# Half-height matmuls in pairs: attention scores and experts of a vision tower on row halves of the array

## The chip, the cores and the metric

One core of one Trainium2 chip runs the kernel. Time is device microseconds (us) of one execution. The median of the three timed runs of the kernel before is 523.23 us.

## The reference, cut to what matters

The input is `x` (4 batches, 64 channels, 128 time steps, 64 variables). A patch embedding turns it into 4 x 1024 tokens of 64 channels. Two residual blocks follow, each on a layer norm of its input: a state-space mixer (not touched) and the block of the change:

```python
h = _rmsnorm(x, ln1_w)                       # 4 batches, 1024 tokens, 64 channels
q = h @ wq.T   # 4 heads of 16;  k, v = h @ wk.T, h @ wv.T   # 2 heads of 16, each for 2 query heads
# rotary embedding on q and k
scores = jnp.where(causal, q @ k.T / 4, -1e30)
y = softmax(scores) @ v
x = x + y @ wo.T
flat = _rmsnorm(x, ln2_w)
weights = top 2 of 8 of softmax(flat @ router_w.T), normalised
for e in range(8):                           # 170 hidden units each
    hh = silu(flat @ w1[e].T) * (flat @ w3[e].T)
    out = out + weights[:, e:e+1] * (hh @ w2[e].T)
```

## The kernel before, in words

Every engine runs its own list, written out by hand, and counts semaphores. Attention lies between two stages of one pass over the chip: norms and the mixer ahead of it, the experts behind it.

**Operands in two parts.** Queries, keys, expert weights and tokens are held as a rounded high part and a low part (the remainder), both float32r, for which TensorE needs one pass. A product takes high x high, high x low and low x high. The score product stacks these three on the rows: `QT` and `KT` have rows 0 to 95 for them (three groups of 32, of which each head uses 16, the other 16 rows of `KT` being zero) and rows 96 to 103 for the row maxima. `QT` and `KT` have two buffers, used by batches in turn, so batches 2 and 3 are brought in by DMAs (`stack_queries`, `stack_keys`) while earlier ones are worked on.

**Maxima.** `max_units` lists, per batch, 38 score tiles of up to 512 columns, query on the rows; a causal mask is first put in the bank by an identity times a mask (`ident_b`, `mask_ts`, line 1190), then the score product adds to it (line 1197). VectorE reduces each (`find_max`, line 898). `ring_slots` strings these units into a list of slots with two turns a batch (and some denominators); slot n uses PSUM bank n modulo 3. A turn transposes the negated maxima of 512 tokens (`split_max`, lines 908 and 910, then line 1179) and `place_max` (line 670) copies them into rows 96 to 103 of `QT`.

**Probabilities.** `prob_unit(b, gi, g)` makes transposed scores minus maxima, keys on the rows, for the two heads of key group g, into two neighbouring banks (3 and 4, or 5 and 6; masks in line 1216, product in line 1218), and ScalarE takes the exponential of both banks in one instruction of up to 1024 columns (line 684). There are 24 such steps a batch; `slots_until` says how many ring slots follow each step. `pv_group` multiplies the exponentials with the values, four heads in four column groups of 32, into bank 7 (line 1231). Side work of the output projection, the second norm and the router is hung into the last batch and the first expert tiles (`attn_at`, `moe_at`).

**Experts.** Two experts form a pair, 340 hidden units in three tiles of 128. There are 8 chunks of 512 tokens, so 32 pairs m and 96 tiles n. Token operands stack the high part (rows 0 to 63) on the low part (rows 64 to 127); weights are there twice. `up(n)` (lines 1318 to 1323) makes gate and value of a tile with two matmuls each, full height. ScalarE takes silu (line 719), VectorE multiplies (line 1011) into a ring of four hidden tiles. `downs` (line 1329) multiplies back in float32, which takes two passes, even and odd expert in column halves; it visits a pair's products in two groups. VectorE scales with the routing weights (`scale_y`, line 1001), GpSimd adds (line 492), `finish` transposes and ScalarE stores.

**Before attention.** GpSimd clears `KT` (line 434) and copies an edge of the input for the second patch batch (line 438); patches are 64 x 64 quarters of the array (line 1044), the row half and the column half both alternating:

```python
for half in range(2):
    rows = slice(CHAN * half, CHAN * (half + 1))
    for q in range(2):
        mm = pe.matmul(ps[CHAN * q:CHAN * (q + 1), 2 * hf + half, 0:256], spec[rows, r, :], ...)
```

`one` (line 1050) is the helper of most other full products in float32. The last work ahead of the scores are the values (line 1131).

## Time and profile before

| | |
|---|---|
| median of three runs | 523.23 us (522.89, 523.23, 525.36) |
| profiled execution | 523.82 us, span 522.0 us |
| mean granted TensorE clock | 0.912 of 2.4 GHz |
| TensorE busy | 469.8 us, 90% of the span |
| weight loads | 243.5 us, 47% |
| VectorE | 284.9 us, 55% |
| ScalarE | 225.1 us, 43% |
| GpSimd | 86.9 us, 17% |

All of these but the first come from one profiled execution. PE is TensorE's matmuls, PEld its weight loads, DVE is VectorE, ACT ScalarE, POOL GpSimd; SPq is the DMA queue of SyncE. Matmuls overlap in the pipeline and their ends are modelled, so the distance from start to start is their price and the duration is not; a busy TensorE need not be at its peak. PEclk is the clock granted to TensorE, 1.00 for 2.4 GHz.

### The profile page before, as it was taken

What the parts mean: (1) busy time and instruction counts of PE and PEld (TensorE: products, weight loads), DVE (VectorE), ACT (ScalarE), POOL (GpSimd) and SP (SyncE); (2) the same over time, 40 slices, a digit from 0 to 9 for tenths busy, and PEclk for the clock granted to TensorE, in tenths of its full rate; (3) what the DMA queues carried; (4) which work ended last, traced back from release to release, by engine and by line L of the source; (5) the groups of instructions that cost most, each with busy time, mean ns of one, the idle gap of its engine ahead of it and who ended that gap; (6) DMA issues with size and microseconds to landing.
All of it is one profiled execution on the core that took longest, in us unless ns stands there. A gap on an engine that the chain in (4) does not pass through costs nothing.

```text
span 522.0 us, 6596 instructions
## 1 busy us (share of the span) xinstructions
PE 469.8 (90%) x2550; PEld 243.5 (47%) x2550; DVE 284.9 (55%) x466; ACT 225.1 (43%) x343; POOL 86.9 (17%) x75
## 2 busy tenths in 40 slices
PE   3999775667999999999999889898999999999996
PEld 3655221222765555555555434443545454454543
DVE  0514736628666557557557746364595545445452
ACT  0027426066202165575575467545433333333331
POOL 6000000003300000200200352011431120311213
PEclk9999868569755599999999989998999999999998
DMA  8840002000666000600600003391302406000000
GB/s 308 340 163 1 0 1 82 0 1 0 119 127 158 1 1 1 121 1 1 123 0 1 1 0 82 73 232 24 82 11 61 116 10 157 15 11 2 10 1 20
DMA packets 12555, 32.07 MB, mean 61 GB/s; under 512 B 6748, under 2 KB 7004, under 8 KB 12012
## 3 DMA queue, kind: packets, MB, share of 16 engines
q1 hardware_dynamic: 7580, 28.11, 20.8%
q10 hardware_dynamic: 4368, 1.97, 1.4%
q0 software_dynamic: 576, 1.57, 1.4%
q8 instruction: 20, 0.33, 0.3%
q14 instruction: 11, 0.09, 0.1%
HBM read 22.08 MB, written 1.18 MB: 45 GB/s over the span
## 4 chain that ended last, share of the span: by engine, by line
PE 74%; DVE 11%; ACT 10%; issue 2%; DMA 1%; POOL 1%; POOLq 0%; SPq 0%; DVEq 0%; ACTq 0%
PE ps L1329 11%; PE ps L1197 8%; PE ps L1050 8%; PE ps L1218 7%; PE ps L1231 6%; PE ps L1318 6%; PE ps L1044 4%; PE ps L1322 4%; PE ps L1319 4%; PE ps L1323 4%; PE ps L1131 2%; PE ps L1216 2%; PE ps L1190 2%; PE ps L1179 2%; PE ps L1358 1%
## 5 line engine op out<-in xcount | busy, mean ns | idle before, releaser
L898 DVE TENSOR_REDUCE small<-ps 128x1 f32<-128x512 f32 (+3 forms) x152 | 93.1, 658 | 58.5 <-PE ps L1197 57.8
L1011 DVE TENSOR_TENSOR work<-early,ps 128x512 f32<-128x512 f32 x96 | 65.6, 687 | 81.7 <-ACT early L719 81.2
L684 ACT ACTIVATE early<-ps 128x1024 f32<-128x1024 f32 (+3 forms) x96 | 77.3, 810 | 69.7 <-PE ps L1218 68.8
L719 ACT ACTIVATE early<-ps 128x512 f32<-128x512 f32 x96 | 57.1, 598 | 109.4 <-PE ps L1319 107.1
L1050 PE MATMUL ps<-work,params 128*128 128x512 f32 (+2 forms) x120 | 60.0, 695 | 17.5 <-DVE work L795 10.4
L1329 PE MATMUL ps<-work,early 128*64 128x512 f32 x256 | 70.6, 624 | 0.0
L1197 PE MATMUL ps<-KT,QT 96*128 96x512 f32 (+3 forms) x192 | 68.6, 451 | 0.0
L1218 PE MATMUL ps<-QT,KT 104*128 104x512 f32 (+3 forms) x192 | 60.9, 401 | 0.4
L492 POOL TENSOR_TENSOR work<-work 128x512 f32<-128x512 f32 x24 | 30.7, 1280 | 152.7 <-DVE work L1001 152.7
L1231 PE MATMUL ps<-early 128*32 128x512 f32 (+3 forms) x384 | 43.5, 519 | 1.2 <-ACT work L661 1.2
L1197 PEld LDWEIGHTS ps<-KT,QT 96*128 96x128 f32 x192 | 40.6, 230 | 6.7 <-DVE small L898 4.2
L1050 PEld LDWEIGHTS ps<-work,params 128*128 128x128 f32 (+2 forms) x120 | 19.8, 197 | 47.8 <-issue 19.3
L1218 PEld LDWEIGHTS ps<-QT,KT 104*128 104x128 f32 x192 | 31.3, 199 | 13.4 <-issue 6.6
L1318 PE MATMUL ps<-KT 128*128 128x512 f32 x72 | 34.5, 479 | 2.4 <-ACT early L719 2.4
L1044 PE MATMUL ps<-early,spec 64*64 64x256 f32 x512 | 31.0, 399 | 0.8 <-DVE spec L744 0.8
L1318 PEld LDWEIGHTS ps<-KT 128*128 128x128 f32 x72 | 13.6, 189 | 38.1 <-ACT early L719 31.7
L1322 PE MATMUL ps<-KT,QT 128*128 128x512 f32 x72 | 28.7, 398 | 0.4 <-DVE work L1011 0.4
L1319 PE MATMUL ps<-KT 128*128 128x512 f32 x72 | 28.5, 396 | 0.0
L1044 PEld LDWEIGHTS ps<-early,spec 64*64 64x64 f32 x512 | 19.5, 141 | 13.3 <-issue 4.9
L1190 PE MATMUL ps<-masks 128*128 128x128 bf16 (+2 forms) x88 | 25.1, 286 | 0.0
L1001 DVE TENSOR_TENSOR work<-ps,early 128x512 f32<-128x512 f32 x32 | 22.1, 691 | 4.7 <-PE ps L1329 1.6
L1329 PEld LDWEIGHTS ps<-work,early 128*64 128x64 f32 x256 | 13.1, 136 | 24.0 <-issue 22.6
(153 smaller groups left out, 534.8 us busy)
## 6 DMA issues: line engine op xcount, KB each, us to landing
early<-routing_weights SPq DMA_DIRECT2D x32, 256.0 KB, 6.2
early<-in_x SPq DMA_DIRECT2D x2, 2304.0 KB, 16.6
early<-in_x SPq DMA_DIRECT2D x2, 2048.0 KB, 12.5
KT<-khigh SPq DMA_DIRECT2D x32, 64.0 KB, 2.3
work<-in_w SPq DMA_DIRECT2D x4, 384.0 KB, 6.0
work<-in_rope SPq DMA_DIRECT2D x2, 512.0 KB, 5.3
QT<-high SPq DMA_DIRECT2D x8, 128.0 KB, 2.4
KT<-klow SPq DMA_DIRECT2D x16, 64.0 KB, 2.6
```

The costliest lines, as they stand in the source:

```text
L684: act.activation(PT[:, G % 4, 2 * g:2 * g + 2, 0:w], ps[:, bank:bank + 2, 0:w], ACT.Exp, scale=float(HD) ** -0.5).then_inc(probs_ready, 1)
L719: act.activation(silu1[:, n % 4, :], ps[:, n % 2, :], ACT.Silu).then_inc(silu_ready, 1)
L898: dve.tensor_reduce(dst, src, AX.X, ALU.max).then_inc(maxed, 1)
L1011: dve.tensor_tensor(hid[:, n % 4, :], silu1[:, n % 4, :], ps[:, 2 + n % 2, :], ALU.mult).then_inc(hid_ready, 1)
L1044: mm = pe.matmul(ps[CHAN * q:CHAN * (q + 1), 2 * hf + half, 0:256], spec[rows, r, :], xb[rows, t:t + 3 * STRIDE + 1:STRIDE, :], start=r == ...
L1050: return pe.matmul(ps[rows, bank, :], lhsT, rhs, start=True, stop=True)
L1197: mm = pe.matmul(ps[:, bank, at:at + ns * P], QT[0:96, b % 2, h // 2, P * tb:P * (tb + 1)], kt, start=not diag, stop=True, skip_group_chec ...
L1218: mm = pe.matmul(ps[:, bank + a, 0:t1 - t0], KT[0:104, b % 2, 2 * g + a, P * j:P * (j + 1)], QT[0:104, b % 2, g, t0:t1], start=not diag, s ...
L1231: mm = pe.matmul(ps[32 * h:32 * h + 32, 7, t0 - HALF * half:HALF], V[:, b, j, h // 2, :], PT[:, G % 4, h, 0:t1 - t0], start=(j == 0), stop ...
L1318: pe.matmul(ps[:, n % 2, :], w1h[:, q, i, :], tk, start=True, stop=False)
L1322: pe.matmul(ps[:, 2 + n % 2, :], w3h[:, q, i, :], tk, start=True, stop=False)
L1329: return pe.matmul(ps[rows, 4 + m % 2, :], w2[:, m % EPAIRS, i + odd, :], hid[:, t % 4, :], start=start, stop=stop)
```

## The change

- **Row halves.** Key group 0 lives on rows 0 to 63, group 1 on rows 64 to 127 of `QT` and `KT`: within a half, 16 rows each of high x high, high x low, four rows for the maxima (against rows of ones in `KT`), and low x high. Each product is one matmul of 64 rows; products of the two halves follow one another on TensorE and go to different banks. All four batches are resident, and all query and key DMAs are issued ahead of the attention.
- **Masks.** Identity and mask are cut in two parts of 64 rows, both laid on both halves, so each mask takes two matmuls.
- **Maxima.** 40 units a batch instead of 38 (a unit has heads of one key group only), ring over four banks (0, 1, 2, 7). The turn now has 128 columns of weights. `place_max` makes four copies instead of two, with a 0/1 scale per row.
- **Probabilities.** `prob_unit(b, gi, a)` makes head a of both key groups, into two of the ring of three single banks (4, 5, 6). The exponential is one instruction per bank. PV goes to bank 3.
- **Experts.** The gate weights are on rows 0 to 63, the value weights on rows 64 to 127, tokens as high and low tile on both halves. A tile's gate and the value of the tile before are made in three pairs of half-height matmuls. The downs of an expert pair are one visit; the ring has six hidden tiles. The weight split on GpSimd is one copy and one subtraction.
- GpSimd clears `KT`, `QT` and `negmax` and sets ones in `KT`; VectorE no longer fills head rows.

The diff, cut to its core (removed counterparts are left out where the lines above show them):

```diff
-        heads = 4 // n if n < 3 else 1
-        for h in range(0, HEADS, heads):
-            units.append((tb, s0, n, h, heads))
+        if n < 3:
+            units += [(tb, s0, n, (0, 1)), (tb, s0, n, (2, 3))]
+        else:
+            units += [(tb, s0, n, (h,)) for h in HEAD_ORDER]
...
-        QT = sb("QT", [P, 2, KV, TOK], F32R)
-        KT = sb("KT", [P, 2, HEADS, TOK], F32R)
+        QT = sb("QT", [P, BATCH, HEADS // KV, TOK], F32R)
+        KT = sb("KT", [P, BATCH, TOK], F32R)
         small = sb("small", [P, 72])
-        negmax = sb("negmax", [P, 2, 4, HEADS, 2], F32R)
+        negmax = sb("negmax", [P, 2, 4, P], F32R)
...
+        toks_high = [QT[:, b, 0, :] for b in range(BATCH)]
+        toks_low = [QT[:, b, 1, :] for b in range(BATCH)]
...
-        AHEAD = 29
+        AHEAD = 31
...
+        def logit_bank(m):
+            return 4 + m % 3
+
         def slot_bank(*slot):
-            return slots.index(slot) % 3
+            return (0, 1, 2, 7)[slots.index(slot) % 4]
...
+            for a in range(HEADS // KV):
                 for g in range(KV):
+                    src = CHAN * (b % 2) + HD * (2 * g + a)
+                    for at, part in ((0, high), (HD, high), (3 * HD, low)):
+                        queue.dma_start(QT[CHAN * g + at:CHAN * g + at + HD, b, a, :].bitcast(F32),
+                                        part[src:src + HD, b // 2, :].bitcast(F32)).then_inc(queries_in[b], 16)
...
+                for g in range(KV):
+                    src = CHAN * (b // 2) + 32 * (b % 2) + HD * g
+                    for at, part in ((0, khigh), (HD, klow), (3 * HD, khigh)):
+                        sp.dma_start(KT[CHAN * g + at:CHAN * g + at + HD, b, :].bitcast(F32),
+                                     part[src:src + HD, :].bitcast(F32)).then_inc(keys_in[b], 16)
+
+            sp.wait_ge(pads_blank, 8)
             sp.wait_ge(rot_split, 2)
             stack_queries(sp, 0)
+            sp.wait_ge(rot_split, 4)
             stack_keys(0)
             stack_queries(sp, 1)
             stack_keys(1)
+            sp.wait_ge(rot_split, len(rot_items))
+            for b in (2, 3):
+                stack_queries(sp, b)
+                stack_keys(b)
...
+                    for to in (slice(0, CHAN), slice(CHAN, P)):
+                        sp.dma_start(toks_high[b][to].bitcast(F32), part_high[p][rows].bitcast(F32)).then_inc(tok_in[b], 16)
+                        sp.dma_start(toks_low[b][to].bitcast(F32), part_low[p][rows].bitcast(F32)).then_inc(tok_in[b], 16)
...
+            pool.memset(qt_flat.bitcast(F32), 0.0).then_inc(pads_blank, 1)
+            pool.memset(negmax[:].rearrange("p c j m -> p (c j m)").bitcast(F32), 0.0).then_inc(pads_blank, 1)
+            pool.wait_ge(pads_blank, 6)
+            pool.memset(kt_flat[32:36].bitcast(F32), 1.0).then_inc(pads_blank, 1)
+            pool.memset(kt_flat[96:100].bitcast(F32), 1.0).then_inc(pads_blank, 1)
+            pool.wait_ge(pads_blank, 8)
...
+            pool.tensor_copy(w_high, w_raw).then_inc(w_rounded, 1)
+            pool.wait_ge(w_rounded, 1)
+            pool.tensor_tensor(w_low, w_raw, w_high.bitcast(F32), ALU.subtract).then_inc(w_split, 1)
...
-                for g in range(KV):
-                    act.activation(cut(QT[96:104, b % 2, g, :], half), ps[96:104, bank, :],
-                                   ACT.Copy).then_inc(maxima_placed, 1)
+                for a in range(HEADS // KV):
+                    for r in (32, 96):
+                        act.activation(cut(QT[r:r + 4, b, a, :], half), ps[r:r + 4, bank, :], ACT.Identity,
+                                       scale=par("head_rows", slice(r, r + 4))[:, a:a + 1]).then_inc(maxima_placed, 1)
...
+                    for a in range(HEADS // KV):
+                        n = 2 * G + a
+                        for g in range(KV):
+                            act.wait_ge(logits_t, 2 * n + g + 1)
+                            act.activation(PT[:, G % 4, 2 * g + a, 0:w], ps[:, logit_bank(2 * n + g), 0:w], ACT.Exp,
+                                           scale=float(HD) ** -0.5).then_inc(probs_ready, 1)
...
+                for g in range(KV):
+                    dve.scalar_tensor_tensor(parts[:, 1, g], most[:, g], -1.0, parts[:, 0, g].bitcast(F32),
+                                             ALU.mult, ALU.subtract).then_inc(negmax_ready, 1)
...
+                if n >= 5 and n % 3 == 2:
+                    scale_y((n - 5) // 3)
                 dve.wait_ge(silu_ready, n + 1)
                 dve.wait_ge(h3_ready, n + 1)
-                if n >= 4:
-                    dve.wait_ge(hid_used, used_after(n - 4))
-                dve.tensor_tensor(hid[:, n % 4, :], silu1[:, n % 4, :], ps[:, 2 + n % 2, :], ALU.mult).then_inc(hid_ready, 1)
-                if n >= 5 and n % 3 == 2:
-                    scale_y((n - 5) // 3)
...
-                bank = slot % 3
-                if slot >= 3:
-                    last_kind, last_b, last_i = slots[slot - 3]
+                bank = (0, 1, 2, 7)[slot % 4]
+                if slot >= 4:
...
+                        mm = pe.matmul(ps[:, bank, P * j:P * (j + 1)], negmax[:, i, j].bitcast(F32), par("ident"),
...
+                    at = ps[:, bank, 0:nh * ns * P].rearrange("p (h s) -> p h s", h=nh)[:, :, (ns - 1) * P:]
+                    for part in range(2):
+                        pe.matmul(at, ident_of[rows, part, :],
+                                  mask_ts[rows, part, :].rearrange("p (h s) -> p h s", h=1).broadcast_to([CHAN, nh, P]),
+                                  start=part == 0, stop=False, skip_group_check=True)
+                for n, h in enumerate(heads):
                     at = n * ns * P
+                    mm = pe.matmul(ps[:, bank, at:at + ns * P], QT[rows, b, h % 2, P * tb:P * (tb + 1)],
+                                   KT[rows, b, P * s0:P * (s0 + ns)], start=not diag, stop=True, skip_group_check=diag)
...
+                banks = [logit_bank(2 * n + g) for g in range(KV)]
                 t0, t1 = max(HALF * half, P * j), HALF * (half + 1)
                 if n == 0:
                     pe.wait_ge(v_placed, 4)
-                if g == 0 and j == 0:
-                    pe.wait_ge(maxima_placed, 4 * b + 2 * half + 2)
+                if a == 0 and j == 0:
+                    pe.wait_ge(maxima_placed, 8 * b + 4 * half + 4)
+                diag = t0 == P * j
                 if n >= 2:
-                    pe.wait_ge(probs_ready, n - 1)
-                diag = t0 == P * j
-                mm.then_inc(logits_t, 1)
+                    pe.wait_ge(probs_ready, 2 * n - 2)
+                for part in range(2 if diag else 0):
+                    for g in range(KV):
+                        if g and not part and n:
+                            pe.wait_ge(probs_ready, 2 * n - 1)
+                        pe.matmul(ps[:, banks[g], 0:P], ident_of[rows_of(g), part, :], mask_st[rows_of(g), part, :],
+                                  start=part == 0, stop=False, skip_group_check=True)
+                for g in range(KV):
+                    if g and n:
+                        pe.wait_ge(probs_ready, 2 * n - 1)
+                    pe.matmul(ps[:, banks[g], 0:t1 - t0], KT[rows_of(g), b, P * j:P * (j + 1)],
+                              QT[rows_of(g), b, a, t0:t1], start=not diag, stop=True, skip_group_check=diag).then_inc(logits_t, 1)
...
+            def part(n, rows, bank, term):
                 m, i = divmod(n, HTILES)
                 k, q = divmod(m, EPAIRS)
+                w, t = ((wh, toks_high), (wl, toks_high), (wh, toks_low))[term]
+                return pe.matmul(ps[:, bank, :], w[rows, q, i, :], cut(t[k // 2], k % 2)[rows], start=term == 0, stop=term == 2)
+
+            def up(n):
+
+                if n < total:
+                    if n % (2 * EPAIRS * HTILES) == 0:
+                        pe.wait_ge(tok_in[n // (2 * EPAIRS * HTILES)], 64)
+                    if n >= 2:
+                        pe.wait_ge(silu_ready, n - 1)
+                if n >= 3:
+                    pe.wait_ge(hid_ready, n - 2)
+                for term in range(3):
+                    if n < total:
+                        mm = part(n, gate_rows, n % 2, term)
+                        if term == 2:
+                            mm.then_inc(h1_ready, 1)
+                    if n:
+                        mm = part(n - 1, value_rows, 2 + (n - 1) % 2, term)
+                        if term == 2:
+                            mm.then_inc(h3_ready, 1)
             total = CHUNKS * EPAIRS * HTILES
+            def downs(m):
+
+                pe.wait_ge(hid_ready, 3 * m + 3)
+                if m >= 2:
+                    pe.wait_ge(gy_ready, m - 1)
+                for i, odd in ((0, 0), (1, 1), (1, 0), (2, 1)):
+                    rows = slice(CHAN, P) if odd else slice(0, CHAN)
+                    mm = pe.matmul(ps[rows, 4 + m % 2, :], w2[:, m % EPAIRS, i + odd, :], hid[:, (3 * m + i) % 6, :],
+                                   start=i == odd, stop=i == odd + 1)
+                mm.then_inc(y2_ready, 1)
...
-            for n in range(total + 2):
-                if n < total:
+            for n in range(total + 3):
+                if n <= total:
                     up(n)
-                if n >= 2:
-                    downs(n - 2)
+                if n >= 5 and n % 3 == 2:
+                    downs((n - 5) // 3)
```

## Rows read from the trace of the kernel before

**Rows 1.** Stages: stretch, its us, busy us (instructions) by engine, clock, DMA.

```profile
145.00:158.00 13.00, 11.35 (x44) 7.50 (x44) 8.38 (x15) 2.01 (x5) 0.00 (x0) 0.50 0.71 137
158.00:182.00 24.00, 24.00 (x84) 13.89 (x83) 16.05 (x28) 4.86 (x6) 0.00 (x0) 0.51 0.31 70
182.00:296.00 114.00, 112.15 (x783) 61.25 (x782) 73.21 (x129) 70.33 (x97) 6.05 (x13) 1.00 0.15 29
296.00:331.00 35.00, 29.90 (x191) 13.53 (x190) 18.25 (x37) 22.41 (x35) 15.24 (x9) 0.95 0.14 31
...
370.00:522.00 152.00, 146.63 (x601) 73.20 (x599) 82.68 (x129) 53.13 (x92) 38.07 (x30) 0.99 0.18 43
```

**Rows 2.** Page, the chain that ended last, share of the span by engine.

```profile
PE 74%; DVE 11%; ACT 10%; issue 2%; DMA 1%; POOL 1%; POOLq 0%; SPq 0%; DVEq 0%; ACTq 0%
```

**Rows 3.** Timeline of TensorE in the experts: start us, us, engine, line, operation.

```profile
451.39 0.50 PE L1318 MATMUL ps<-KT 128*128 128x512 f32 x1
451.73 0.40 PE L1319 MATMUL ps<-KT 128*128 128x512 f32 x1
451.96 0.39 PE L1322 MATMUL ps<-KT,QT 128*128 128x512 f32 x1
...
453.11 0.39 PE L1323 MATMUL ps<-KT,khigh 128*128 128x512 f32 x1
453.43 1.08 PE L1329 MATMUL ps<-work,early 128*64 128x512 f32 x4
454.43 0.50 PE L1318 MATMUL ps<-KT 128*128 128x512 f32 x1
...
456.57 0.50 PE L1318 MATMUL ps<-KT 128*128 128x512 f32 x1
```

**Rows 4.** Timeline of TensorE, patch products and the first full ones.

```profile
16.54 17.96 PE L1044 MATMUL ps<-early,spec 64*64 64x256 f32 x288 [0.78 <-DVE spec L744]
34.43 1.98 PE L1050 MATMUL ps<-H,params 128*128 128x512 f32 x4
```

**Rows 5.** Timeline of ScalarE and VectorE in the experts.

```profile
453.08 0.60 ACT L719 ACTIVATE early<-ps 128x512 f32<-128x512 f32 x1 [0.32 <-PE ps L1319]
...
453.71 0.69 DVE L1011 TENSOR_TENSOR work<-early,ps 128x512 f32<-128x512 f32 x1 [0.23 <-ACT early L719]
```

**Rows 6.** Timeline of TensorE in attention at full clock.

```profile
191.43 0.23 PE L1190 MATMUL ps<-masks 128*128 128x128 bf16 x1
...
191.79 0.23 PE L1190 MATMUL ps<-masks 128*128 128x128 bf16 x1
...
199.16 0.29 PE L1216 MATMUL ps<-masks 128*128 128x128 bf16 x2
...
199.80 0.39 PE L1197 MATMUL ps<-KT,QT 96*128 96x512 f32 x1
```

**Rows 7.** Timeline around the last turn: maxima, turn, copies, router.

```profile
295.44 1.29 DVE L898 TENSOR_REDUCE small<-ps 128x1 f32<-128x512 f32 x2 [0.94 <-PE ps L1197]
...
299.21 1.03 PE L1179 MATMUL ps<-params,negmax 128*8 128x128 f32 x8 [1.80 <-DVE negmax L910]
...
300.29 1.07 ACT L670 ACTIVATE QT<-ps 8x512 fp32r<-8x512 f32 x2 [2.39 <-PE ps L1179]
...
314.71 1.93 PE L1275 MATMUL ps<-params,work 128*128 128x16 f32 x16 [0.86 <-DVE work L944]
```

**Rows 8.** Timeline of GpSimd at the start.

```profile
1.81 6.93 POOL L434 MEMSET KT<- 128x8192 f32 x1
18.86 0.88 POOL L438 COPY early<-early 128x512 f32<-128x512 f32 x1 [10.12 <-DMA early<-in_x]
```

**Rows 9.** Timeline of SyncE's DMA queue, queries and keys.

```profile
129.83 2.52 SPq L340 DMA_DIRECT2D QT<-high  x4
...
140.23 2.49 SPq L377 DMA_DIRECT2D KT<-khigh  x4
```

**Rows 10.** Timeline of TensorE, the value products ahead of attention.

```profile
134.77 10.90 PE L1131 MATMUL ps<-params,work 64*128 64x32 f32 x64 [1.14 <-DVE work L868]
```

216 lines of the change are left out of this document (63 added, 153 removed).

## The prediction

> **What bounds the kernel now.** I read the table by stage first [rows 1]. TensorE is busy nearly all the time in three of its stages: from 158 to 182 us (24.00 of 24), from 182 to 296 us (112.15 of 114) and from 370 us to the end (146.63 of 152). In the second of these VectorE is busy for 73.21 us and ScalarE for 70.33, 64 and 62%; in the third about half and a third. The reader is also to see the granted clock: 0.50 up to 182 us, that is 1.2 GHz, though TensorE was busy throughout, and 1.00 (2.4 GHz) from then on. The chain of work that ended last is TensorE for 74% of the span [rows 2]. The change therefore goes at the right engine; what matters is how soon the next one binds.
>
> The stages are: attention from 145 to 331 us (0 to 145 us is hardly touched), experts from 331 to 522 us.
>
> **What a full matmul costs.** In the experts four up matmuls of 512 columns start 0.23 us apart (451.73, 451.96, and so on) [rows 3]. A visit of the down products (two matmuls of two passes each) begins 0.32 us after the last up matmul (453.11 to 453.43), so 0.09 more than 0.23, and lasts until the next up matmul (453.43 to 454.43, so 1.00); behind it the first up matmul takes 0.34 (451.39 to 451.73), again 0.11 more. A visit costs 1.00 + 0.09 + 0.11 = 1.21 us. One expert pair (three hidden tiles) has 12 up matmuls and two visits: 12 x 0.23 + 2 x 1.21 = 5.18, and the rows have it: 451.39 to 456.57 is 5.18 us.
>
> **Do two row halves run at the same time?** The single-pass products of the change are not in the trace. The nearest rows are the patch products, 64 x 64 quarters of the array with 256 columns: 288 of them in 17.96 us, 62 ns each [rows 4]. Four full-array matmuls of the same type and 512 columns take 1.98 us [rows 4]; less about 0.2 for the first's way through, that is 0.44 each, so 0.22 us for 256 columns. 62 ns is 3.5 times faster: four quarters, two of them on each row half, overlap, their weight loads included. So I price a pair of row halves in two banks at 0.23 us, as one full matmul. The bound on the other side is no overlap, 0.46 us: the patch stream feeds one column in two clocks, this one a column in every clock, and no row has that.
>
> **The experts.** The stacked high and low parts gave four matmuls per hidden tile; now three terms each run as a pair, first matmul rows 0 to 63, value rows 64 to 127. Per expert pair:
> - ups: 9 x 0.23 = 2.07 instead of 2.76, -0.69;
> - downs: four downs in one visit, 1.00 + two more pass pairs of 0.43 = 1.86, + 0.20 = 2.06 instead of 2.42, -0.36;
> - a new wait. Three ups now stand in a row between two visits, and the third needs hidden tile n-1. Counted from the first up's start: its last matmul starts at 0.11 + 0.46 = 0.57 and its result is there at 0.96 (0.39 each, [rows 3]); silu follows 0.04 us after a result and takes 0.60, the multiply 0.69 [rows 5]. The multiply of the tile before, which the value half lets go only now, takes until 0.96 + 0.04 + 0.69 = 1.69; the third up would be due at 0.11 + 6 x 0.23 = 1.49 and starts at about 1.75: +0.26. Behind it on TensorE's queue stand only the downs. If it is hidden after all it is 0.
>
> 5.18 - 0.69 - 0.36 + 0.26 = 4.39 us. 32 expert pairs: -0.79 x 32 = **-25 us** (-33 with the wait hidden). The vector engine needs 3 x 0.69 + 0.69 = 2.8 of the 4.39 us, so it does not bind. The silu table switches and the second pair's side work stay. The weight split on GpSimd, now half as much, lies in the 15.24 us that GpSimd was busy in the 35 us before the experts [rows 1]: even without it the stage starts when the last PV product is done, so 0. The ring of six hidden tiles replaces the waits of four; nothing stood on them.
>
> **Attention, TensorE's side.** Warm prices: a plain 512-column score matmul 0.23, a masked one 0.36 (191.43 to 191.79) [rows 6], so a mask 0.13. Per batch there are now 40 score units instead of 38: 16 plain, 24 masked. Plain ones go to 0.115 each (-1.8). A masked one has two mask parts of 0.13 on its own row half, 0.26 + 0.23 = 0.49, but its neighbour does the same on the other half: 0.245 instead of 0.36, -0.12 x 22, and two units more of about 0.2: -2.2. Probability products: 48 a batch, 24 of 512 columns at 0.23 and 8 each of 384, 256, 128 at about 0.18, 0.12, 0.07, in proportion and a little over, 8.5 us; half is -4.2. Their masks (0.64 - 0.46 = 0.18 per masked step, 199.16 to 199.80 [rows 6]) have two parts but overlap: 0. That is -8.2 us a batch at full clock. The PV products do not change. The turn (eight matmuls in 1.03 us) has 128 columns of weights instead of 8; sixteen router matmuls with such weights take 1.93, also 0.12 each [rows 7]: 0.
>
> **The other engines' side.** A 512-column maximum comes every 0.60 us on VectorE (two in 1.29, one in 0.69), and 512 columns come every 0.49 us on ScalarE (two in 1.07, of which the first fills 0.58) [rows 7]. Cutting an exponential in two adds one start of about 0.07 us a step, off the path while TensorE binds; 0.07 x 96 = 7 us if not. place_max goes from 2 to 4 copies, +1.0 us x 8. Stage by stage:
> - 145 to 158 us: bound by the maxima and the turn; the two copies more (+1.0) stand against pair work on a slow clock: 0, bounds -1 and +1.
> - 158 to 182 us: 24 us at half clock. What is left of batch 0's units, 26, needs 26 x 0.6 = 16 us on VectorE; with the waits 18: -6. If the slow clock binds still, -2.
> - 182 to 296 us: three batches, -8.2 x 3 = -25 gives 89. VectorE's work there is, a batch, 28 units of 512 columns, 8 of 384 and 4 of 256: 28 x 0.60 + 8 x 0.47 + 4 x 0.34 = 22, and 3 for splitting the maxima and dividing, 75 in all. ScalarE's is 24 x 0.49 + 8 x 0.39 + 8 x 0.28 + 8 x 0.18 = 18.5, four copies twice 3.9, two of PV and two for the denominators 2: 73. Both leave 15% of the 89. Three engines so close, coupled by banks, don't overlap wholly; I give back 6, between 0 and the 16 of rival 1: **-19**.
> - 296 to 331 us: 16 steps of the last batch, 2/3 x 4.2 = -3; the second layer's side work stays: -3 (0 if that chain binds).
>
> Sum: -28 in attention.
>
> **Before 145 us.** GpSimd's first clearing took 6.93 us for 8192 columns from 1.81 us [rows 8]. Now 12288 + 1024 columns and twice 4096 on four rows: 1.81 + 10.4 + 0.9 + 7 = 20 us; the edge copy that started at 18.86 slips 1.3 us. Its reader is the second half of the second patch batch: 16.54 + 192 x 0.062 = 28.4 [rows 4], so 0 (its price without that cover is 1.3). SyncE now waits for the clearing too, but at 129 us: 0. VectorE's eight row fills go; it was next wanted when the first batch ended, at 24.5 or later: 0. SyncE issues four DMAs in 2.5 us [rows 9]. Before, 6 query and 12 key DMAs were issued from 129.83 to 142.72. Now 12 query DMAs from 129.83 end at 137.4 and 6 key ones at 141.2; TensorE is in the value products until 145.67 anyway [rows 10]: 0. If it were not, the start would come 1.5 us earlier; if the queue slowed, later by what it slowed. Then 18 for batch 1 to 152.5, 36 for batches 2 and 3 to 175, the weights behind them: first wanted after 250 us.
>
> **The sum.** The profiled execution took 523.8 us (span 522.0), the median of three is 523.2. 523.8 - 25 - 28 = 470.8; against the median **470 us**.
>
> **Rivals.**
> 1. *Hand-over of banks binds attention.* The exponentials now go through three single banks: the second product of a pair waits for the first exponential of the pair before, 0.39 + 0.04 + 0.60 = 1.03 us after that pair began, and with it wait the score units and PV queued behind. For: ScalarE and VectorE have only 15% of slack. Against: a step has about 1.2 us of TensorE work. Then 182 to 296 gives 3 instead of 19: 470 + 16 = 486 us. The page "TensorEngine Tiling" of the Trainium skill (Performance Considerations) says that tiling speeds TensorE up but not the emptying of PSUM, which may then bind. Fully by that rule 182 to 296 could not fall under the 76 us of either emptying engine, which my sum leaves room for.
> 2. *The half clock holds on.* It held for 24 us of busy TensorE [rows 1]. With more waiting it may return or not be left at 182. A matmul takes up to twice as long then. If 28 of the 95 us that remain there are worked off at 1.2 GHz, up to 28 us more: 498 us.
> 3. *The halves don't overlap in single-pass streams* (slower). About 288 pairs in the experts and 150 full-width ones in attention, 0.23 us more each: +101, 572 us. It decides from a pair price of 0.35 us: 53/438 = 0.12 over 0.23. The quarters of [rows 4] speak against it.
> 4. *All better*: nothing given back, the new wait hidden: 470 - 6 - 8 = 456 us.
>
> **Chances.** The forecast (462 to 480) 0.5, bank hand-over 0.2, clock 0.12, all better 0.1, no overlap 0.06, and 0.02 for a clock that stays low through the whole of attention. The range 454 to 502 holds the first four and leaves out the rest and their tails. A measurement here tells 0.5%, 2.6 us: faster 0.91, the same 0.02, slower 0.07.
>
> **What would show it.** Per expert pair 4.4 us, with starts of gate and value matmuls a few ns apart; if 0.23 apart, rival 3. One down visit of 1.9 us. A wait of the third up on the multiply. Attention from 145.6 to about 303 us; TensorE's busy share in it about 85 to 90%, VectorE's and ScalarE's up to 75%. If TensorE waits most for the exponentials, rival 1; the clock row tells rival 2. The first score matmul still at 145.6.

## The result, and the profile after

The changed kernel takes 518.3 us (median of 20 runs, 514.6 to 521.3), the kernel before 523.1 in runs beside it; the ratio is 0.992, 95% interval 0.989 to 0.995. The forecast was 470, its range 454 to 502. The profiled execution took 520.9 us, its span is 519.0. The gain is 4 or 5 us where 53 were forecast. Some executions of a kernel come out some per cent longer at a lower granted clock; the ratios leave the slowest of them out, the medians do not (h4's four executions below took 501, 501, 511 and 515 us).

Stages of the changed kernel, columns as in [rows 1]:

```profile
145.00:158.00 13.00, 10.64 (x61) 8.86 (x61) 7.94 (x17) 2.22 (x5) 0.00 (x0) 0.50 0.59 95
158.00:182.00 24.00, 18.64 (x135) 11.64 (x135) 15.39 (x30) 9.99 (x22) 0.00 (x0) 0.69 0.62 107
182.00:296.00 114.00, 99.11 (x936) 50.72 (x940) 73.66 (x141) 81.51 (x175) 0.45 (x1) 0.94 0.04 10
296.00:331.00 35.00, 25.76 (x150) 10.58 (x142) 17.16 (x35) 21.75 (x44) 9.97 (x6) 0.85 0.25 53
...
370.00:519.00 149.00, 133.36 (x784) 66.87 (x783) 81.24 (x131) 52.47 (x92) 41.90 (x33) 0.97 0.21 51
```

Chain that ended last, against [rows 2]:

```profile
PE 62%; DVE 15%; ACT 15%; issue 5%; DMA 1%; POOL 1%; POOLq 0%; DVEq 0%; SPq 0%; ACTq 0%
```

TensorE now stands where before it hardly did: busy 99 of 114 us instead of 112, with VectorE no busier than before and ScalarE 11 us busier. What it waits for, between 159 and 296 us (engine, line <- releaser: us in total, times, longest), is below. The weight loader PEld often waits while earlier matmuls still run, so these sums show whom TensorE waits for and do not add up to its idle time. Before:

```profile
PEld ps L1216 <- ACT early L684: 10.6, 13, 1.2
...
PEld ps L1197 <- DVE small L898: 3.8, 11, 0.7
PEld ps L1218 <- ACT early L684: 3.4, 4, 0.8
```

and after (L669 is the exponential, L655 the copy of the turned maxima):

```profile
PEld ps L1208 <- ACT early L669: 22.5, 38, 1.8
...
PEld ps L1213 <- ACT early L669: 9.4, 15, 1.0
PE ps L1208 <- ACT early L669: 7.7, 15, 1.7
PEld ps L1213 <- ACT QT L655: 7.4, 3, 2.5
ACT QT L655 <- PE ps L1168: 6.0, 6, 1.9
PE ps L1213 <- ACT QT L655: 6.0, 3, 2.0
```

The experts did get shorter. Timeline of TensorE there, against [rows 3] (L1308 ups, L1338 downs):

```profile
449.01 1.65 PE L1308 MATMUL ps<-QT,KT 64*128 64x512 f32 x12
450.93 0.97 PE L1308 MATMUL ps<-QT,KT 64*128 64x512 f32 x6 [0.27 <-DVE work L998]
451.82 1.94 PE L1338 MATMUL ps<-work,early 128*64 128x512 f32 x8
453.69 0.50 PE L1308 MATMUL ps<-QT,KT 64*128 64x512 f32 x2
```

Two ups are six pairs. The third starts 450.93 - 449.01 = 1.92 us after the first; the visit of downs takes 453.69 - 451.82 = 1.87. The expert pair is 453.69 - 449.01 = 4.68 us, where before had 5.18 and the forecast 4.39.

Two lengths are compared from here on, each from a kernel's own profile: *attention*, from the first score product to the start of the last product with V, and *experts*, from there to the span's end. Before: 145.7 to 330.4, 184.7 us, then 191.6. After: 146.5 to 336.1, **189.6** us, then **182.9**. So attention, where 28 us were to be won, lost 5, and the experts won 8.7 of 25. Attention comes out alike in kernels with the same code up to its end (188.7 and 189.7 beside 189.6; 179.9 twice; 165.6 and 165.8), so differences of a microsecond or two can just be read. Expert stages with the change's code scatter more, between 182.9 and 186.0. The time of the first score product lies between 141.4 and 147.3 us in the profiles below, though little or nothing ahead of it was edited, and that is part of the difference of two totals.

The granted clock is a part of every attention length: its mean there is 0.89 before and 0.87 after, but lies between 0.83 and 0.93 in the runs below. A third length leaves it out. *Batch 1* runs from the last product with V of batch 0 to that of batch 1. Where the clock was 1.00 throughout, kernels with the same attention code agree within 0.1 us. Before, then after, columns as in [rows 1]:

```profile
212.40:251.60 39.20, 38.35 (x273) 20.90 (x269) 25.21 (x46) 24.39 (x35) 2.90 (x6) 1.00 0.21 40
```

```profile
210.80:249.60 38.80, 32.61 (x328) 16.55 (x329) 25.28 (x51) 29.20 (x63) 0.00 (x0) 1.00 0.00 1
```

TensorE is busy for 5.7 us less a batch, and the batch is only 0.4 us shorter: the rest went into waits. ScalarE's busy time is 29.2 us, where the forecast's 73 us for three batches comes to 24.3 each.

### The profile page after: what moved, and what is told of

Same layout as the page of the kernel before. It is cut to its first block, busy times and chain, and to the rows that moved or that the text cites. A ratio compares the mean times of both kernels' runs of the same rounds, so it can differ in the third digit from the quotient of the medians.

```text
span 519.0 us, 7683 instructions
## 1 busy us (share of the span) xinstructions
PE 426.2 (82%) x2974; PEld 218.3 (42%) x2974; DVE 276.8 (53%) x474; ACT 244.1 (47%) x455; POOL 87.0 (17%) x64
## 4 chain that ended last, share of the span: by engine, by line
PE 62%; DVE 15%; ACT 15%; issue 5%; DMA 1%; POOL 1%; POOLq 0%; DVEq 0%; SPq 0%; ACTq 0%
PE ps L1308 12%; PE ps L1338 10%; PE ps L1035 9%; PE ps L1225 6%; PE ps L1213 5%; PE ps L1029 5%; PE ps L1187 4%; ACT QT L655 3%; DVE work L998 3%; DVE small L878 3%; ACT early L669 3%; PE ps L1208 2%; PE ps L1168 2%; PE ps L1116 2%; PE ps L1350 2%
## 5 line engine op out<-in xcount | busy, mean ns | idle before, releaser
L669 ACT ACTIVATE early<-ps 128x512 f32<-128x512 f32 (+3 forms) x192 | 83.2, 490 | 47.0 <-PE ps L1213 45.7
L1308 PE MATMUL ps<-QT,KT 64*128 64x512 f32 x576 | 85.6, 416 | 13.0 <-DVE work L998 7.4
L1308 PEld LDWEIGHTS ps<-QT,KT 64*128 64x128 f32 x576 | 51.5, 186 | 53.6 <-ACT early L704 26.8
L1338 PE MATMUL ps<-work,early 128*64 128x512 f32 x256 | 62.7, 611 | 0.8 <-DVE work L998 0.8
L1213 PE MATMUL ps<-QT,KT 64*128 64x512 f32 (+3 forms) x192 | 52.0, 449 | 7.4 <-ACT QT L655 6.0
L1187 PE MATMUL ps<-KT,QT 64*128 64x512 f32 (+3 forms) x192 | 52.5, 453 | 0.3 <-DVE small L878 0.3
L1208 PE MATMUL ps<-masks 64*128 64x128 bf16 x256 | 26.0, 229 | 12.7 <-ACT early L669 9.3
L1213 PEld LDWEIGHTS ps<-QT,KT 64*128 64x128 f32 x192 | 25.0, 201 | 25.3 <-ACT early L669 13.0
L1187 PEld LDWEIGHTS ps<-KT,QT 64*128 64x128 f32 x192 | 30.3, 227 | 3.9 <-DVE small L878 3.1
L655 ACT ACTIVATE QT<-ps,params 4x512 fp32r<-4x512 f32 x32 | 21.8, 680 | 20.4 <-PE ps L1168 19.8
L1338 PEld LDWEIGHTS ps<-work,early 128*64 128x64 f32 x256 | 15.7, 138 | 31.7 <-issue 21.3
L1208 PEld LDWEIGHTS ps<-masks 64*128 64x128 bf16 x256 | 10.4, 96 | 41.3 <-ACT early L669 27.7
```

What stands on the lines that cost most here:

```text
L669: act.activation(PT[:, G % 4, 2 * g + a, 0:w], ps[:, logit_bank(2 * n + g), 0:w], ACT.Exp, scale=float(HD) ** -0.5).then_inc(probs_ready, 1)
L1187: mm = pe.matmul(ps[:, bank, at:at + ns * P], QT[rows, b, h % 2, P * tb:P * (tb + 1)], KT[rows, b, P * s0:P * (s0 + ns)], start=not diag, ...
L1208: pe.matmul(ps[:, banks[g], 0:P], ident_of[rows_of(g), part, :], mask_st[rows_of(g), part, :], start=part == 0, stop=False, skip_group_che ...
L1213: pe.matmul(ps[:, banks[g], 0:t1 - t0], KT[rows_of(g), b, P * j:P * (j + 1)], QT[rows_of(g), b, a, t0:t1], start=not diag, stop=True, skip ...
L1308: return pe.matmul(ps[:, bank, :], w[rows, q, i, :], cut(t[k // 2], k % 2)[rows], start=term == 0, stop=term == 2)
L1338: mm = pe.matmul(ps[rows, 4 + m % 2, :], w2[:, m % EPAIRS, i + odd, :], hid[:, (3 * m + i) % 6, :], start=i == odd, stop=i == odd + 1)
```

## The experiments

Medians, ratios to the kernel before with their 95% intervals, the two lengths, the mean granted clock of the attention, and batch 1 where the clock was 1.00 throughout (a dash where it was not):

| run | median us | ratio | attention | clock in it | batch 1 | experts |
|---|---|---|---|---|---|---|
| before | 523.1 | 1 | 184.7 | 0.89 | 39.2 | 191.6 |
| the change | 518.3 | 0.992 (0.989-0.995) | 189.6 | 0.87 | 38.8 | 182.9 |
| a1 | 511.3 | 0.979 (0.973-0.985) | 183.0 | 0.87 | 37.1 | 186.0 |
| a2 | 522.8 | 1.001 (0.998-1.005) | 190.2 | 0.86 | 38.8 | 185.9 |
| a3 | 525.0 | 1.001 (0.997-1.005) | 193.4 | 0.84 | - | 185.9 |
| a4 | 519.7 | 0.992 (0.989-0.996) | 189.5 | 0.86 | 38.8 | 182.9 |
| h1 | 516.4 | 0.984 (0.975-0.994) | 184.1 | 0.86 | - | 184.4 |
| h2 | 513.1 | 0.979 (0.970-0.988) | 183.6 | 0.87 | 38.0 | 184.9 |
| h3 | 491.3 | 0.941 (0.936-0.947) | 162.0 | 0.93 | 35.1 | 184.8 |
| h4 | 506.0 | 0.959 (0.951-0.967) | 173.8 | 0.91 | 36.7 | 183.4 |
| p1 | 517.7 | 0.989 (0.985-0.994) | 180.9 | 0.89 | 38.5 | 191.7 |
| b1 | 520.5 | 0.992 (0.988-0.996) | 181.4 | 0.93 | 39.3 | 191.5 |
| c0 | 509.8 | 0.973 (0.968-0.978) | 179.9 | 0.87 | 36.2 | 183.7 |
| x2 | 533.8 | 1.019 (1.013-1.024) | 197.2 | 0.83 | 38.8 | 190.0 |
| m1 | 511.2 | 0.978 (0.972-0.983) | 188.7 | 0.88 | 38.8 | 176.8 |
| m2 | 520.3 | 0.992 (0.988-0.996) | 189.7 | 0.87 | 38.8 | 183.3 |
| c1 | 490.7 | 0.937 (0.932-0.942) | 168.1 | 0.87 | 34.7 | 177.0 |
| c3 | 484.0 | 0.927 (0.922-0.932) | 165.6 | 0.93 | 35.4 | 177.1 |
| c4 | 506.3 | 0.971 (0.966-0.977) | 179.9 | 0.87 | 36.2 | 178.6 |
| c5 | 497.4 | 0.950 (0.944-0.955) | 165.8 | 0.93 | 35.4 | 183.5 |

The blocks of code show the core of each edit, with the rest cut.

### More banks for the logits (a2, a3)

```
-            return 4 + m % 3                    # logit_bank
+            return 4 + m % 4
-                        if g and not part and n:
-                            pe.wait_ge(probs_ready, 2 * n - 1)
-            return (0, 1, 2, 7)[slots.index(slot) % 4]
+            return slots.index(slot) % 3
```

> The changed kernel with a fourth logit bank (4 to 7) and a ring of three (0, 1, 2) for the maxima: a pair of row-half logits never waits for the second of two exponentials. Theory H (the hand-over of three single banks took the attention's gain: TensorE stood some 22 to 50 us in waits for exponentials between 159 and 296 us): the attention gets 8 to 12 us shorter, about 508 us in all. Rival S (ScalarE's own work, 192 exponentials of 0.49 us and 32 copies of 0.68, sets the pace whatever the banks): 2 us at most, 516. Rival C (the lower clock that comes with a TensorE that is less full): nothing, and the waits only move.

a3 has besides one exponential over both banks of a pair:

```
+                        act.activation(PT[:, G % 4, a:HEADS:2, 0:w], ps[:, bank:bank + 2, 0:w], ACT.Exp,
```

> As the kernel with four logit banks, and the two banks of a pair are read by one exponential (96 of some 0.80 us in place of 192 of 0.49): the row halves with the old hand-over. Theory H expects what it expects of four banks, 508 us. Rival S expects more than from four banks alone, since ScalarE loses some 6 us of its 81 between 182 and 296 us: 508 where four banks alone gave 516. Rival C: nothing.

Theory H fell: 190.2 and 193.4 us of attention, no better than 189.6, and a2's batch 1 is 38.8 us as in the change. In a2 the waits for exponentials halved, but the score products (L1187), now on three banks, wait for VectorE. The same view, same stretch, of a2:

```profile
PEld ps L1206 <- ACT early L669: 11.5, 16, 0.8
PEld ps L1209 <- ACT QT L655: 7.4, 3, 2.5
PEld ps L1209 <- ACT early L669: 6.3, 9, 0.8
PEld ps L1187 <- DVE small L878: 6.2, 13, 1.1
PEld ps L1182 <- DVE small L878: 5.7, 18, 0.8
```

A bank moved from one ring to the other moves the wait with it.

### Less work for the two engines that empty the banks (a1, h1 to h4)

a1, the copies of the turned maxima (half of them are cut to one column, so the maxima of two heads of four are left out):

```
+                        w = 1 if a else HALF
+                        act.activation(cut(QT[r:r + 4, b, a, :], half)[:, 0:w], ps[r:r + 4, bank, 0:w], ACT.Identity,
```

> The changed kernel, with half of the copies of the row maxima (the 16 that fill the second head of each pair) cut to one column, so the maxima of two heads of four are left out: ScalarE has about 16 x 0.6 = 10 us less to do, spread over 8 places. Rival S, and a theory that the copies are what holds the exponentials up at each turn: 5 to 8 us faster than the change, about 511. Theory H: 1 to 3 us, since the banks still bind between the turns.

h1 cuts the exponential (`0:w // 2`; the other half of each tile of probabilities stays at 1.0), h2 the reduction (`src[:, :, 0:ns * P // 2]`; half of the keys are left out of the maximum), h3 both with the copies of a1, and h4 is a2 with the reduction of h2.

> The changed kernel with every exponential cut to half of its width (the other half of the probabilities is a constant; GpSimd writes it long before), so half of that part of the result is left out. The four-bank runs took the logits' waits away and the same time came back as waits of the score products for VectorE. Theory L (TensorE's in-order queue stands by turns behind two chains, matmul to consumer and back, over seven banks; whichever chain is cut shorter gives time): exponentials of some 0.29 us in place of 0.49 give 8 to 12 us, 508. Rival E (the attention stands at its own matmul time, as the busy share of 87% between 182 and 296 us would suggest): 3 us at most, 515.

> The changed kernel with every reduction for the row maxima over the first half of its columns: half of the maxima's input is left out. VectorE's 0.63 us a unit become about 0.36, and its busy time in the attention falls by some 45 us. Theory L in the form that with a ring of four the score products hardly wait (4.8 us of waits for VectorE between 159 and 296): 2 to 4 us faster, 515. If VectorE's chain bound as much as ScalarE's: 8 or more, 510.

> The changed kernel with half exponentials, half maxima and 16 of the copies of the maxima cut to one column (what these leave out is left out): both consumers get out of TensorE's way. This gives the floor of TensorE's own queue in the attention. Theory L: the attention ends 19 us or more earlier than in the change, as the forecast from matmul times alone had it: 499 or less. Rival E (matmul time binds): about 510, no better than the narrow copies alone.

> Four logit banks and a ring of three for the maxima as before, with the reductions halved. Four logit banks alone gave back what they saved as waits of the score products (35.4 us from start to start between 182 and 296 us in place of 25.3). Theory L: cheap reductions lift just these, and this run is 10 us or more faster than four banks alone: 512 or less, and faster than half maxima with the ring of four. Rival C (the lower clock takes what the waits give up) or E: 518 or more.

One at a time they take 6.6 (a1), 5.5 (h1) and 6.0 us (h2) off the attention, 18 together; all at once (h3) 27.6, down to 162.0 us. (h1's total alone would not show it: its interval overlaps the change's.) This is h3's row of the stretch from 182 to 296 us:

```profile
182.00:296.00 114.00, 101.26 (x945) 49.78 (x937) 54.48 (x141) 60.40 (x187) 10.79 (x6) 0.96 0.05 11
```

Not all of the 27.6 us is a matter of waits: the mean clock of h3's attention is 0.93, the change's 0.87. At the same clock, batch 1 is 37.1 us in a1, 38.0 in h2 and 35.1 in h3, against the change's 38.8. h3's:

```profile
192.00:227.10 35.10, 32.27 (x332) 16.43 (x324) 16.43 (x50) 20.01 (x63) 0.00 (x0) 1.00 0.00 1
```

TensorE has as much work as in the change (32.27 us busy, there 32.61) and needs 3.7 us less for it. So its waits for the two emptying engines are real, and rival E fell: the busy share of 87% was not a bound. Over four batches that is an estimated 15 of the 27.6 us. The rest goes with the clock; whether the clock was higher because waits were missing was not tested. That h3 gives more than the three runs together is no sign that one engine hid the other's cost, since the three ran at 0.86 and 0.87. The row also gives the size of the matmul gain: with the emptying halved, batch 1 is 4.1 us shorter than before, where the forecast had 8.2.

h4 shows the other side of a2. With full reductions the fourth logit bank was worth nothing (38.8 us for batch 1 with and without it), with halved ones it is worth 1.3 us a batch (36.7 against h2's 38.0). The attention's 9.8 us between h4 and h2 (173.8, 183.6) hold the clock as well, 0.91 against 0.87.

### The same on the kernel before (p1), and the hand-over alone (b1)

p1 is before with both edits of h1 and h2, without the copies.

> The kernel before with half exponentials and half maxima (what they leave out is left out), the control of the run that halved both in the changed kernel. Theory L: before was bound by TensorE's own matmuls in the attention (99% busy from 182 to 296 us), so cheaper consumers give it little: its waits for ScalarE and VectorE between 159 and 296 sum to about 25 us with overlaps, of which at most 8 come out at the end: 515 or more. Rival: before too was held by hand-overs, and gains as much as the changed kernel did (over 20 us).

b1 is before with single-bank exponentials and the change's split of the banks:

```
+                        for a in range(2):
+                            m = 2 * n + a
+                            act.wait_ge(logits_t, m + 1)
+                            act.activation(PT[:, G % 4, 2 * g + a, 0:w], ps[:, 3 + m % 3, 0:w], ACT.Exp,
```

> The kernel before with the change's hand-over alone: one exponential per bank, three single logit banks (3, 4, 5), a ring of four (0, 1, 2, 6) for the maxima, all products over full rows as before, experts as before. Theory H2 (the hand-over costs by itself, since the second logit of a pair waits for the second exponential of the pair before): the attention gets 4 to 8 us longer, 527 to 531. Theory L as the other runs have it (before has TensorE work enough to hide its waits: halving both consumers gave it only 5 us): 2 us or less either way, 523 to 525; the hand-over binds only once TensorE's matmuls are shorter.

p1's attention is 3.8 us shorter and its batch 1 0.7 (38.5 against 39.2): the kernel before was bound by matmuls, as theory L has it. The edits of h3 include narrow copies that p1 lacks, but the kernel before has only half as many copies to make. b1's attention is 3.3 us shorter, not longer. That alone shows little, as its clock was 0.93 against 0.89; but its batch 1 at full clock is 39.3 us against 39.2:

```profile
208.00:247.30 39.30, 38.45 (x270) 20.95 (x270) 25.26 (x46) 25.95 (x59) 2.89 (x6) 1.00 0.21 40
```

So the new hand-over costs next to nothing while TensorE has full-row matmuls to do. The lost time of the change is no property of its hand-over alone; it shows when TensorE's work between two waits gets short.

### Sharing the copies (c0)

```
-                for a in range(HEADS // KV):
-                    for r in (32, 96):
+                for a in range(HEADS // KV):        # ScalarE: rows 96 to 99
+                    act.activation(cut(QT[96:100, b, a, :], half), ps[96:100, bank, :], ACT.Identity,
+                    dve.tensor_scalar(cut(QT[32:36, b, a, :], half), ps[32:36, bank, :],   # VectorE
```

> The changed kernel with the four copies of each turn shared: ScalarE writes rows 96 to 99, VectorE rows 32 to 35, nothing left out. Cutting half of the copies to one column gave 7 us. If VectorE's copies (some 0.6 us each) run beside ScalarE's, the place where TensorE waits for all of them shrinks from 2.8 to 1.4 us at eight turns: 4 to 7 us faster than the change, 511 to 514. If VectorE's queue is the tighter one (its reductions wait behind), nothing: 518.

9.7 us off the attention (179.9) at the same mean clock, 0.87, and 2.6 off batch 1 (36.2), with nothing left out. One turn of the change, then the like place of c0 (timeline; L655 and L654 are ScalarE's copies, L902 VectorE's):

```profile
234.75 2.80 ACT L655 ACTIVATE QT<-ps,params 4x512 fp32r<-4x512 f32 x4 [0.80 <-PE ps L1168]
...
237.58 2.29 ACT L669 ACTIVATE early<-ps 128x512 f32<-128x512 f32 x4
...
238.23 0.23 PE L1208 MATMUL ps<-masks 64*128 64x128 bf16 x2 [1.71 <-ACT early L669]
```

```profile
227.02 1.25 ACT L654 ACTIVATE QT<-ps,params 4x512 fp32r<-4x512 f32 x2 [0.81 <-PE ps L1178]
227.54 1.41 DVE L902 TENSOR_SCALAR QT<-ps,params 4x512 fp32r<-4x512 f32 x2
...
228.57 2.29 ACT L668 ACTIVATE early<-ps 128x512 f32<-128x512 f32 x4 [0.30 <-PE ps L1224]
...
229.23 0.23 PE L1219 MATMUL ps<-masks 64*128 64x128 bf16 x2 [0.44 <-ACT early L668]
```

Four copies in a row (2.80 us) push every later exponential back, and TensorE stands behind these. Shared, they end beside each other and the wait is 0.44.

### The weight split beside the last maxima (a4), and the two halves of the change (x2)

```
+            pool.wait_ge(maxima_placed, 8 * BATCH)
             pool.tensor_copy(w_high, w_raw)
```

> The changed kernel, with GpSimd's split of the expert weights held back until the last maxima are placed, so that it no longer runs beside VectorE's split of the last maxima (3.36 us for a pair of operations where the pattern shows some 0.4). If that meeting costs what the trace shows (TensorE idle 3.8 us ahead of the last turn, then at the lower clock to 309 us), the change gets 3 to 5 us shorter, about 514. If the last turn had no one waiting for it, nothing changes, and if the split then comes late for the experts it is slower.

The change, GpSimd's subtraction (L463) and VectorE's last split of the maxima (L895):

```profile
297.09 3.45 POOL L463 TENSOR_TENSOR KT<-work,KT 128x1536 fp32r<-128x1536 f32 x1
...
297.30 3.36 DVE L895 SCALAR_TENSOR_TENSOR negmax<-small,negmax 128x8 fp32r<-128x8 f32 x2
...
300.81 2.05 PE L1168 MATMUL ps<-params,negmax 128*128 128x128 f32 x8 [3.78 <-DVE negmax L895]
```

and a4:

```profile
296.91 0.26 DVE L896 SCALAR_TENSOR_TENSOR negmax<-small,negmax 128x8 fp32r<-128x8 f32 x2
...
297.32 1.13 PE L1169 MATMUL ps<-params,negmax 128*128 128x128 f32 x8 [0.52 <-DVE negmax L896]
```

The meeting is real, and a4's turn comes 3.5 us earlier. But attention is 189.5 us. Stages of a4:

```profile
314.00:320.00 6.00, 5.44 (x27) 3.06 (x27) 2.12 (x5) 2.12 (x5) 2.98 (x2) 0.65 0.37 72
320.00:326.00 6.00, 5.65 (x19) 1.56 (x18) 2.26 (x7) 3.22 (x8) 0.00 (x0) 0.50 1.00 215
```

and of the change:

```profile
314.00:320.00 6.00, 4.70 (x25) 1.98 (x23) 3.86 (x5) 5.94 (x12) 3.07 (x3) 1.00 0.00 0
320.00:326.00 6.00, 5.49 (x37) 2.22 (x36) 1.49 (x6) 3.78 (x8) 2.44 (x2) 1.00 0.61 121
```

a4 kept its lead up to the router products (4.5 us: 314.56 against 319.04) and then ran at 1.2 GHz to 326, where the change was granted 2.4; at 327 us 0.3 us of the lead was left. So the clock took back what the removed wait gave. Which of the two kernels gets which stretch was not controlled. The moved split met another VectorE operation (3.58 us instead of 0.69, from 303.40), at no cost to the lead.

x2 is the change's attention with the experts of before.

> The changed attention with the experts of before: whole-row ups, each term on both row halves, the hidden rows in a ring of four, two visits of downs per expert pair. It splits the change in two. If the parts add as the two profiles have it (attention +5 us, experts -9), this is 4 to 6 us slower than before and 9 slower than the change: about 527. Rival: the experts' start is slow because of what the attention leaves (clock, late weights), and the old experts would be slower still behind the new attention: 531 or more.

Its experts take 190.0 us, 1.6 less than before's and 7.1 more than the change's, as the first theory has it, but the total, 533.8 us, is the one that the rival named (531 or more). The attention came out 7.6 us longer than the change's, with the same code but for GpSimd's split of the weights and the DMAs that bring them, and that was not expected. Its batch 1 is 38.8 us, as the change's; the loss comes later. The weights of before are split in both row halves, 3072 columns instead of 1536, and TensorE's wait ahead of the last turn grew with it, from 3.8 to 5.1 us (x2, GpSimd busy 14.43 us of the stretch):

```profile
296.00:331.00 35.00, 25.87 (x114) 9.89 (x112) 14.04 (x20) 17.40 (x35) 14.43 (x9) 0.68 0.14 31
```

The clock there is 0.68 instead of 0.85, and 0.83 instead of 0.87 over the attention, so this is a wait and the clock behind it; the two were not separated.

### The expert pair (m1, m2)

m1, a third bank for the values from step 36 on:

```
+                return 2 + n % 2 if n < 36 else (2, 3, 7)[n % 3]
-                    pe.wait_ge(hid_ready, n - 2)
+                    pe.wait_ge(hid_ready, n - 2 if n < 39 else n - 3)
```

> The changed kernel with three banks for the experts' values (2, 3, 7) from step 36 on, where bank 7 is free: the third up of a pair no longer waits for VectorE's multiplication of two steps before, but of three. Theory V (that wait is what the steady pair of 4.68 us has over the 4.39 forecast): the pairs from step 39 on lose 0.2 us each, until the silu's bank binds: 4.48, some 4 us in all, 514. Rival G (the gate's bank, released by ScalarE, binds at the same moment, so the wait only changes its name): 4.68 still, 518.

m2, downs in two visits, VectorE's scaling behind the hidden tile:

```
-                if n >= 5 and n % 3 == 2:
-                    downs((n - 5) // 3)
+                if n >= 3:
+                    downs(n - 3)
```

> The changed kernel with the downs of an expert pair in two visits, as before, instead of one, and nothing else. By the forecast's step one visit is worth 0.36 us a pair, 32 pairs: 11 us slower, 529. Rival: with two visits the third up's value wait of 0.42 us finds cover under the downs, so that the pair is as long as with one visit: 518, or a little less.

TensorE in m1, then in m2 (timeline):

```profile
440.06 1.94 PE L1342 MATMUL ps<-work,early 128*64 128x512 f32 x8
441.93 2.61 PE L1308 MATMUL ps<-QT,KT 64*128 64x512 f32 x18
444.47 1.94 PE L1342 MATMUL ps<-work,early 128*64 128x512 f32 x8
```

```profile
448.53 1.08 PE L1335 MATMUL ps<-work,early 128*64 128x512 f32 x4
449.54 1.67 PE L1308 MATMUL ps<-QT,KT 64*128 64x512 f32 x12
451.14 1.08 PE L1335 MATMUL ps<-work,early 128*64 128x512 f32 x4
452.15 0.96 PE L1308 MATMUL ps<-QT,KT 64*128 64x512 f32 x6
453.04 1.08 PE L1335 MATMUL ps<-work,early 128*64 128x512 f32 x4
```

m1's pair is 4.41 us, 0.27 shorter than the change's (theory V); that is 4.9 us over the steps 36 to 93 (89.2 against 94.1), of the 7 in the median. m2's is 453.04 - 448.53 = 4.51, which is near 5.18 less the 0.69 of the ups, so its two visits leave hardly a wait. In the change the wait can be read at the third up: due 0.11 + 6 x 0.23 = 1.49 us after the first, it starts at 1.92, 0.43 late, and m1 takes 0.27 of that away. m1's weight loader still waits 0.42 us at its third up for the silu:

```profile
443.57 0.53 PEld L1308 LDWEIGHTS ps<-QT,KT 64*128 64x128 f32 x6 [0.42 <-ACT early L704]
```

In the total m2 is no different from the change: over steps 36 to 93 it is 2.6 us shorter (91.55 against 94.14), over the first 36 4.0 longer (77.2 against 73.2).

### Together (c1, c3, c4, c5)

> A version meant to beat both: four logit banks, a ring of three for the maxima, each reduction over half of its keys (the shift of a softmax cancels in the quotient, so a maximum over part of the keys is enough where nothing overflows), the copies of the turned maxima shared by VectorE (rows 32 to 35) and ScalarE (96 to 99), and three value banks in the experts. Theory L: below the run with four banks and half maxima alone (506) by some 5 us for ScalarE's copies and 3 to 4 for the value banks: 496 to 500. If VectorE's copies come late in its own queue, they cost what they save: 503.

> The combined version (reductions over half of the keys, shared copies, three value banks) with the change's own banks: three for logits, ring of four for the maxima. Against the combined run with four logit banks (490.7), theory L says the fourth logit bank is what cheap maxima make worth having: this is 7 to 10 us slower, 498 to 501. If the banks do not matter once copies are shared: 491.

> The changed kernel with the shared copies and the three value banks, every reduction over all of its columns, so nothing is left out anywhere. If the two gains add (9 us for the copies, 5 to 7 for the banks): 503 to 505.

> The combined version with a ring of four (half maxima, shared copies, three value banks) and the downs in two visits. If one down visit is worth the forecast's 0.36 us a pair as soon as the value wait is gone, this is some 8 to 11 us slower than the same with one visit (484): 492 or more. If the two visits only cover waits that the silu's bank leaves in any case, it is the same within 2 us.

c3 is the fastest kernel of the study, 484.0 us, 7.3% under before. c1, with the fourth logit bank, takes 490.7, which I had expected the other way. But the attention lengths (168.1 for c1, 165.6 for c3) were reached at mean clocks of 0.87 and 0.93; batch 1 at full clock is 34.7 us in c1 and 35.4 in c3. So the fourth bank is worth 0.7 us a batch at one clock, and the total does not show it. c5 is 6.4 us slower than c3 in the experts, 4.1 of them in the first 36 steps; over the steps 36 to 93 it is 2.3, or 0.12 a pair, so one visit is not worth the forecast's 0.36 even with the third value bank. The profiled executions differ by 10 us, the medians by 13; of the 10, another 3.7 lie ahead of the first score product (147.0 against 143.3). c4 leaves nothing out and needs no assumption on the data, 506.3 us. c1, c3 and c5 take the maximum over half of each unit's keys: a softmax doesn't depend on its shift, but an exponent that overflows does, so they hold for inputs like these alone.

## Why the prediction was wrong

- **A pair of row halves costs one matmul (0.23 us): right.** In m2 six pairs take 1.60 us from visit to visit (449.54 to 451.14); less the 0.20 of the two changeovers that is 0.23 each. Its expert pair is 0.67 us shorter than before's, and rival 3 is out.
- **Ahead of 145 us nothing: right.** The first score product is at 146.5 instead of 145.7, inside what unedited code scatters.
- **The failing step: "182 to 296 us ... gives 89 ... I give back 6", and with it the whole sum of attention.** The sum was made per engine (75 us VectorE, 73 ScalarE, both under 89), as if an engine with 15% of slack had no say. TensorE works through one queue and stands by turns for an exponential, a maximum and a copy. Measured at full clock, a batch is 38.8 us instead of 39.2, where the forecast had 8.2 less before the giving back. Cutting the emptying engines' work about by half brings it to 35.1 (h3). So at least 3.7 us a batch, 11 over the three, are waits for them instead of the 6.
- **"-8.2 us a batch" of matmul time: mis-sized as well.** TensorE is busy for 5.7 us less a batch, and even with the emptying halved the batch is 4.1 shorter than before. Which product or mask the missing 2.5 us of busy time belong to stays open.
- **ScalarE's 73 us: mis-sized.** Its batch is 29.2 us busy, 88 for three, as much as the 89 us that the stage was to take. So its slack of 15% was not there. One exponential of 512 columns was priced at 0.49 us; four in a row take 2.29, 0.57 each.
- **place_max, "+1.0 us x 8" on ScalarE's list only: mis-sized.** Four copies take 2.80 us, and they are on the path. Sharing them alone gives 9.7 us.
- **Rival 1, the hand-over, had the right sign but the wrong cause.** TensorE did wait most for exponentials, as it said. But more logit banks didn't cure it (a2) and before doesn't mind it (b1). The Trainium skill's rule on tiling ("TensorEngine Tiling (Array Packing)", Performance Considerations), that the emptying of PSUM may bind behind faster matmuls, goes with h3: less emptying gives time. But neither emptying engine was full in the change's batch 1, 29.2 and 25.3 us of 38.8.
- **Rival 2, the clock, took a part.** The stages had 0.94, then 0.85 where before had 1.00 and 0.95. The half batch from 249.6 to 272.3 us ran at 0.85 and took 22.7 us, where its like in batch 1, at full clock, took 19.9; and from 291.1 us to the end of attention the change took 45.0 at 0.89, before 39.6 at 0.96. These two places are more than the whole loss of 4.9 us; the second holds the split of the maxima beside GpSimd too. So the waits took the gain, and the lower clock, with that meeting, made a loss of it. How far the clock fell because of the waits stays open.
- **The experts, 4.39 a pair: visit right, wait mis-sized.** 1.87 us was the visit's forecast too (1.86). The wait was put at 0.26; the third up starts 0.43 late. The sum took releases as immediate, 0.04 us from result to silu. VectorE's multiply ended at 450.10 + 0.69 = 450.79 and TensorE's third up started 0.14 us later, at 450.93; and when the value's bank is free, the gate's is not (m1). With 0.5 instead of 0.79 a pair the steps 36 to 93 are 8.8 us shorter (94.1 against 102.9) instead of 15.
- **"The silu table switches and the second pair's side work stay": wrong in effect.** The first 36 steps gained 2.2 us (75.4 to 73.2), not 9.5. There TensorE stands for ScalarE's and VectorE's other work; that shorter ups only make it stand longer is the likely reading, but no run tests it. The end lost 2.3 us.

In sum: attention +5 for -28, experts -9 for -25.

## What to carry to other kernels

Where one in-order engine feeds two others through a few buffers, price a faster feeder by the waits in its queue, and not by the busy time of the others. Halve the work of the engines behind it, in the old kernel and in the new one: the pair of runs p1 and h3 (0.7 us a batch against 3.7) tells where the gain goes. Short operations at a rare event (the four copies) are on the path if the hot operations queue behind them. And compare stretches that ran at the same granted clock before you compare stages: c1 and c3, b1 and before, and half of h3's gain read differently at one clock.

## What the hardware showed that I had not expected

- Two VectorE operations of 8 columns, 0.26 us when GpSimd is idle (a4), take 3.36 us beside a GpSimd subtraction of 3.45 us, and end with it. The Trainium skill has this as a rule ("SBUF — State Buffer", "SBUF: two separate sides"): a VectorE operation with two inputs in SBUF and a GpSimd operation that reads SBUF share a pair of ports, and the later one is blocked for the whole of the other. The trace agrees. The operation ahead of them has one input from SBUF and took 0.18 us, starting with the subtraction at 297.09; but such an operation isn't always spared, for in x2 the same one, started behind a GpSimd copy of 1.47 us, took 1.37.
- A busy share can be high without being a bound: TensorE's busy time in batch 1 is 32.6 us in the change and 32.3 in h3, and the batch took 38.8 and 35.1.
- ScalarE and VectorE copying from one bank, on rows 96 to 99 and 32 to 35, do not disturb each other: 1.25 and 1.41 us for two each, overlapping, where ScalarE alone needs 2.80 for four.
